# Token rounds of a gated block: how the router's logits are multiplied, where the routing values lie, and the order of TensorE and GpSimd

### Which function is being tuned?

```python
    x = x + jnp.tanh(g_xattn[0]) * conv_memory(ctx_1024, layernorm(x))
    x = x + jnp.tanh(g_ffn[0]) * mx_linear(layernorm(x))       # blocks of 32, grid of FP6 E2M3
    x = x + jnp.tanh(g_xattn[1]) * cross_attention(layernorm(x), ctx_1024)   # 77 keys
    x = x + jnp.tanh(g_ffn[1]) * moe(layernorm(x))

    # mx_linear
    scales = max(max|block| / 7.5, eps); q = nearest_on_grid(block / scales)
    out = (q * scales) @ wd.T + bias
    # cross_attention
    Up = relu(passage @ U_w.T); Uq = D_param * relu(question @ U_w.T)
    out = softmax(Up @ Uq.T) @ rep
    # moe: 8 experts, 512 -> 2048 -> 512, capacity 1.25 * tokens / 8
    probs = softmax(t @ Wr); idx = argmax(probs); pmax = max(probs)
    pos = rank of the token in its expert; kept = pos < cap
    out = where(kept, expert(idx, t), t) * where(kept, pmax, 1)
```

### Which lines change?

The router's product is turned around: the weights' 16 columns (high and low parts of 8 experts) become the stationary operand and the 512 tokens of the group the moving one, so 8 matmuls of 512 columns replace 32 of 16 columns. The result `p_lT` (16 x 512) is copied to SBUF by ScalarE (`lT`) and turned back by four small transposes (`turn_logits`) behind `project(2)`. The sums of the logits are formed in one reduction over four parts (`lq`), and `lg`, `rw` and `rd` lie in a PSUM bank. GpSimd's dequantising waits for all four tiles of `q8`, no longer tile by tile. On TensorE `linear(2)` stands ahead of the transposes of `al` and `linear(3)` ahead of `attend(0)`; VectorE's and ScalarE's lists are reordered with it.

```diff
+        p_lT = bank[1][0:2 * E, :]
...
+        lg = rw = o_banks[0][:, 0:T * E].rearrange("p (j e) -> p j e", j=T)
+        rd = o_banks[0][:, T * E:2 * T * E].rearrange("p (j e) -> p j e", j=T)
...
-        lb, lg, rsc = (small(n, T, E) for n in ("lb", "lg", "rsc"))
+        lT = tb("lT", [2 * E, G], F32)
+        lq = small("lq", T, 4, E)
...
                 if a is not None:
+
+                    wait(pool, v_q, T * (a + 1))
+                    settled(pool)
                     for j in range(T):
-
-                        wait(pool, v_q, T * a + j + 1)
-                        settled(pool)
                         pool.tensor_tensor(n1[:, j, :].rearrange("p (n c) -> p n c", c=BLK),
                                            q8[:, j, :].rearrange("p (n c) -> p n c", c=BLK),
                                            s64[:, j, :].unsqueeze(2).to_broadcast([P, NB, BLK]),
...
                 if final(d):
                     chances()
+                if a is not None:
+                    rstd("b", a)
                 if d is not None:
                     wait(act, p_ca, d + 1)
                     wait(act, p_co, T * d)
                     wait(act, p_lb, d)
                     act.activation(alT_hi[:, :], b_s[0:L, :], ACT.Copy).then_inc(a_th, 1)
                 if a is not None:
-                    rstd("b", a)
                     wait(act, v_ln["b"], LN * (a + 1))
                     wait(act, p_bt, T * a)
...
+                if c is not None:
+                    wait(act, p_lt, c + 1)
+                    wait(act, p_la, c)
+                    act.activation(lT[:, :], p_lT, ACT.Copy).then_inc(a_lt, 1)
...
-                def logits(j):
-
-                    if j == 0:
-                        wait(pe, v_la, c)
-                    js = slice(j * P, j * P + P)
-                    for k in range(KB):
-                        for part in (x2T_hi, x2T_lo):
-                            last = pe.matmul(q_la[:, j, :], part[:, k, js], wr_hl[:, k, :], start=(k == 0 and part is x2T_hi),
-                                             stop=(k == KB - 1 and part is x2T_lo), skip_group_check=True)
-                    if j == T - 1:
-                        last.then_inc(p_la, 1)
+                def logits(k):
+
+                    if k == 0 and b is not None:
+                        wait(pe, v_x2, T * b + 3)
+                    for part in (x2T_hi, x2T_lo):
+                        last = pe.matmul(p_lT, wr_hl[:, k, :], part[:, k, :], start=(k == 0 and part is x2T_hi),
+                                         stop=(k == KB - 1 and part is x2T_lo))
+                    if k == KB - 1:
+                        last.then_inc(p_lt, 1)
+
+                def turn_logits():
+                    if c is None:
+                        return
+                    wait(pe, a_lt, c + 1)
+                    wait(pe, v_la, c)
+                    for j in range(T):
+                        last = pe.transpose(q_la[:, j, :], lT[:, j * P:j * P + P], ident[0:2 * E, 0:2 * E])
+                    last.then_inc(p_la, 1)
...
                 if draining:
                     project(0)
+                linear(2)
                 if d is not None:
                     for j in range(T):
                         wait(pe, a_al, T * d + j + 1)
                         last = pe.transpose(b_s[0:L, j * P:j * P + P], al[:, j, :], ident[:, :])
                     last.then_inc(p_ca, 1)
-                linear(2)
                 if draining:
                     project(1, logits)
+                linear(3)
                 attend(0)
-                linear(3)
                 attend(1)
                 if not draining:
                     project(0)
                     project(1, logits)
                 attend(3)
                 project(2)
+                turn_logits()
                 turn_quantised(0)
                 turn_quantised(1)
                 project(3)
...
                     shift("b", a)
+                if not final(d):
+                    scaled_logits()
+                add_linear(2)
                 if d is not None:
                     wait(dve, a_th, d + 1)
                     dve.tensor_tensor(alT_lo[:, :], b_s[0:L, :], alT_hi[:, :].bitcast(F32), ALU.subtract).then_inc(v_tl, 1)
                     dve.reciprocal(srd[:, :], ssm[:, :]).then_inc(v_sm, 1)
                     wait(dve, v_sm, 3 * d + 3)
                     dve.tensor_scalar(scf[:, :], srd[:, :], gx[:, ds(d, 1)], None, ALU.mult).then_inc(v_scf, 1)
-                if not final(d):
-                    scaled_logits()
-                    if not final(e):
-                        scale_of_y()
+                if not final(d) and not final(e):
+                    scale_of_y()
+                if d is not None and not final(c) and not final(d):
+                    positions()
                 if final(c):
                     routed()
-                add_linear(2)
                 add_attention(0)
                 late_stats(0)
                 if final(e):
                     routed()
                     scale_of_y()
                 elif d is not None and not final(c) and not final(d):
-                    positions()
                     routed()
                 add_linear(3)
                 add_attention(1)
...
                     wait(dve, p_lb, d + 1)
                     if c is not None:
                         wait(dve, p_la, c + 1)
-                    dve.tensor_reduce(lb[:, :, :], two_parts(q_lb), AX.X, ALU.add).then_inc(v_r, 1)
-                    wait(dve, v_r, 8 * d + 1)
-                    dve.tensor_tensor(lb[:, :, :], lb[:, :, :], per_expert(scf), ALU.mult).then_inc(v_r, 1)
-                    wait(dve, v_r, 8 * d + 2)
+                    dve.tensor_tensor(parts_at(0), q_lb[:, :, :], per_expert(scf, 2 * E), ALU.mult).then_inc(v_r, 1)
+                    wait(dve, v_r, 7 * d + 1)
                     wait(dve, v_la, d + 1)
-                    dve.tensor_tensor(lg[:, :, :], lb[:, :, :], la[:, :, :], ALU.add).then_inc(v_r, 1)
+                    dve.tensor_reduce(lg[:, :, :], lq[:, :, :, :].rearrange("p j w e -> p j e w"), AX.X,
+                                      ALU.add).then_inc(v_r, 1)
                 if c is not None:
                     wait(dve, p_la, c + 1)
                     if d is not None:
-                        wait(dve, v_r, 8 * d + 3)
-                    dve.tensor_reduce(la[:, :, :], two_parts(q_la), AX.X, ALU.add).then_inc(v_la, 1)
+                        wait(dve, v_r, 7 * d + 2)
+                    dve.tensor_copy(parts_at(2), q_la[:, :, :]).then_inc(v_la, 1)
                 if d is not None:
-                    wait(dve, v_r, 8 * d + 3)
+                    wait(dve, v_r, 7 * d + 2)
                     dve.tensor_reduce(rmx[:, :], lg[:, :, :], AX.X, ALU.max).then_inc(v_r, 1)
-                    wait(dve, v_r, 8 * d + 4)
+                    wait(dve, v_r, 7 * d + 3)
                     dve.tensor_tensor(rd[:, :, :], lg[:, :, :], per_expert(rmx), ALU.subtract).then_inc(v_r, 1)
-                    wait(dve, v_r, 8 * d + 5)
+                    wait(dve, v_r, 7 * d + 4)
 
```

More of the change, by code:

```diff
@@ L143, in flamingo_two_layers @@
         wr_hl, cwr = tb("wr_hl", [P, KB, 2 * E], F32R), tb("cwr", [L, B, 2 * E], F32R)
-        la = small("la", T, E)
         sum_c, nm_c, sq_c, rs_c = small("sum_c", T), small("nm_c", T), small("sq_c", T), small("rs_c", T * T)
@@ L148, in flamingo_two_layers @@
         smx, nbx, ssm, srd, scf = (small(n, T) for n in ("smx", "nbx", "ssm", "srd", "scf"))
-        rmx, rd, re_, rsum, rp = small("rmx", T), small("rd", T, E), small("re_", T, E), small("rsum", T), small("rp", T)
-        rw, rwm, oh, ohb = small("rw", T, E), small("rwm", T), small("oh", T, E), small("ohb", T, E, dt=BF16)
+        rmx, rsc, re_, rsum, rp = small("rmx", T), small("rsc", T, E), small("re_", T, E), small("rsum", T), small("rp", T)
+        rwm, oh, ohb = small("rwm", T), small("oh", T, E), small("ohb", T, E, dt=BF16)
         cntb = small("cntb", E, dt=BF16)
@@ L155, in flamingo_two_layers @@
         pay = small("pay", T, 2)
-        inputs_end, smalls_end = 2 * KB * CN * 4, smalls_size[0]
-        assert smalls_end >= inputs_end
+        inputs_end = 2 * KB * CN * 4
+        tb("smalls_room", [P, inputs_end // 4 + 2 * NC - smalls_size[0] // 4], F32)
+        assert smalls_size[0] == inputs_end + 2 * NC * 4
         with nc.sbuf_tensor("stage", [P, RING, 2, D], F32) as stage:
@@ L179, in flamingo_two_layers @@
         g_u, g_x1, g_xb, g_xd, g_y = (sem("g_" + n) for n in ("u", "x1", "xb", "xd", "y"))
[L181 to L185, removed]
+        a_n1, a_bh, a_sq, a_ch, a_uh, a_st, a_al, a_th, a_tt, a_sd, a_re, a_mc, a_md, a_lt = (
+            sem("a_" + n) for n in ("n1", "bh", "sq", "ch", "uh", "st", "al", "th", "tt", "sd", "re", "mc", "md", "lt"))
+        p_bt, p_bm, p_ct, p_cu, p_cs, p_cr, p_ca, p_co, p_la, p_lb, p_dp, p_lt = (
```

(28 more changed lines are left out.)

### Where does the old version spend its time?

The page is one execution under the profiler, slowest core; times in us unless marked ns, Lnnn a source line. Parts: engine busy times, 40 slices in busy tenths (PEclk is TensorE's granted clock), DMA queues, the critical chain, the costliest instruction groups (busy, mean ns, idle before and its releaser), DMA issues.

```text
span 2077.6 us, 35395 instructions
## 1 busy us (share of the span) xinstructions
PE 1945.7 (94%) x11276; PEld 1681.7 (81%) x11277; DVE 982.1 (47%) x2270; ACT 733.9 (35%) x1691; POOL 776.7 (37%) x803
## 2 busy tenths in 40 slices
PE   4589999999999939999999999999999999999997
PEld 2568787787788728989889998999898898899986
DVE  3678999999998472333311142114224124112331
ACT  2235656656656442332411142114214114211231
POOL 0556576676674232342411142114305115211250
PEclk9589999999999959999999999999999999999999
DMA  6221343353343464341510043004305104300220
GB/s 198 98 88 43 138 174 120 130 172 117 138 163 102 162 209 123 97 142 42 168 42 30 30 143 94 30 30 141 108 16 180 36 30 154 95 30 30 75 87 11
DMA packets 152270, 208.81 MB, mean 101 GB/s; under 512 B 12830, under 2 KB 78622, under 8 KB 152197
## 3 DMA queue, kind: packets, MB, share of 16 engines
q1 hardware_dynamic: 111125, 114.14, 17.4%
q0 software_dynamic: 15728, 43.38, 6.9%
q10 hardware_dynamic: 25344, 50.33, 6.7%
HBM read 140.98 MB, written 68.37 MB: 101 GB/s over the span
## 4 chain that ended last, share of the span: by engine, by line
PE 82%; DVE 7%; issue 3%; DVEq 1%; ACT 1%; POOL 1%; POOLq 0%; ACTq 0%
PE bank L785 24%; PE bank L793 23%; PE bank L1469 9%; PE bank L1398 7%; PE bank L733 6%; PE bank L753 6%; PE bank L1450 2%; DVE x2T_lo L1788 1%; PE bank L711 1%; PE bank L742 1%; PE bank L1406 1%; DVE lg L1903 1%; DVE xdT_lo L1788 1%; DVE lb L1900 1%; DVE rd L1913 0%
## 5 line engine op out<-in xcount | busy, mean ns | idle before, releaser
L893 DVE SCALAR_TENSOR_TENSOR hT_lo<-bank,hT_hi 128x256 fp32r<-128x256 f32 x352 | 149.3, 424 | 671.4 <-ACT hT_hi L661 669.6
L661 ACT ACTIVATE hT_hi<-bank 128x256 fp32r<-128x256 f32 x352 | 135.1, 384 | 748.3 <-PE bank L785 733.5
L785 PE MATMUL bank<-inT_hi,w_lo 128*128 128x256 f32 x1408 | 398.5, 283 | 0.0
L785 PE MATMUL bank<-inT_lo,w_hi 128*128 128x256 f32 x1408 | 398.3, 283 | 0.0
L785 PE MATMUL bank<-inT_hi,w_hi 128*128 128x256 f32 x1408 | 396.9, 282 | 0.6 <-DVEq L941 0.6
L785 PEld LDWEIGHTS bank<-inT_hi,w_hi 128*128 128x128 f32 x1408 | 269.0, 191 | 14.3 <-DVEq L941 1.0
L793 PE MATMUL bank<-w_hi,hT_hi 128*128 128x512 f32 x704 | 279.9, 398 | 0.0
L785 PEld LDWEIGHTS bank<-inT_lo,w_hi 128*128 128x128 f32 x1408 | 269.0, 191 | 12.0
L793 PE MATMUL bank<-w_lo,hT_hi 128*128 128x512 f32 x704 | 277.7, 394 | 0.0
L793 PE MATMUL bank<-w_hi,hT_lo 128*128 128x512 f32 x704 | 274.1, 389 | 0.0
L785 PEld LDWEIGHTS bank<-inT_hi,w_lo 128*128 128x128 f32 x1408 | 269.0, 191 | 0.0
(11 more groups left out here) (312 smaller groups left out, 4019.2 us busy)
## 6 DMA issues: line engine op xcount, KB each, us to landing
stage<-in_L_ffn_W_dram SPq DMA_DIRECT2D x256, 256.0 KB, 3.1
X<-in_x_dram SPq DMA_DIRECT2D x16, 1024.0 KB, 5.3
t_d<-tt ACTq DMA_DIRECT2D x16, 1024.0 KB
x_d<-x ACTq DMA_DIRECT2D x16, 1024.0 KB
out_dram<-y ACTq DMA_DIRECT2D x16, 1024.0 KB, 8.4
xs<-in_x_dram SPq DMA_DIRECT2D x16, 768.0 KB
cw_a<-in_L_xattn_conv_w_dram SPq DMA_DIRECT2D x2, 1024.0 KB, 17.5
cw_b<-in_L_xattn_conv_w_dram SPq DMA_DIRECT2D x2, 1024.0 KB, 19.7
```

The source lines that it names most:

```text
L661: act.activation(hT_hi[:, f % 4, :], hb[f % 4][:, 0:CN], ACT.Relu).then_inc(e_hh, 1)
L785: last = pe.matmul(hb[f % 4][:, 0:CN], l[:, k, fs], r[:, k, :], start=(n == 0), stop=(n == 3 * KB - 1))
L893: dve.scalar_tensor_tensor(out=hT_lo[:, f % 4, :], in0=hb[f % 4][:, 0:CN], scalar=0.0, in1=hT_hi[:, f % 4, :].bitcast(F32), op0=ALU.max, o ...
```

### What were the times without the change?

| what | value |
|---|---|
| time, median of 3 runs | 2079.48 us (2077.41 to 2081.95) |
| profiled execution, its own time | 2079.27 us |
| profiled execution, span | 2077.6 us |
| TensorE (PE) busy, whole span | 1945.7 us (94%) |
| 300 to 600 us (steady rounds): TensorE busy | 291.5 of 300 us, granted clock 1.00 |
| the same stretch: VectorE (DVE) busy | 274.8 of 300 us |
| the same stretch: GpSimd (POOL) busy | 195.8 of 300 us |
| the same stretch: ScalarE (ACT) busy | 177.4 of 300 us |

### Did it help?

Run time stayed within half a per cent, down by 0.16%.

The changed kernel took 2077.11 us (median of 20 runs, 2075.34 to 2079.30) against 2079.94 us (median of 20, 2077.16 to 2083.92). The ratio is 0.9984, with a 95% interval of 0.9977 to 0.9991: faster by 2.8 us, not by 36. The profiled execution took 2079.30 us, the longest of the 20, and spans 2077.6 us, the same span as before: the traces show where time moved, but not the 2.8 us between the medians.

A forecast was written before the change was run, and what follows sets the result against it. The prediction took TensorE, nearly always busy, to bound the token rounds: 1.2 + 2.1 - 0.6 = 2.7 us per round over 16 rounds, first and last gaining less, about 36 us. It forecast 2044 us, range 2032 to 2063.

The forecast's parts named there:

- VectorE gets room and keeps up, and the new waits cost about 0.6 us per round: Token rounds: `lg`-like steps free some 2.4 us, `q` 1 to 1.5; new waits at dequantising and `linear(3)` cost 0.6.
- TensorE is nearly always busy and paces the rounds, so what it saves is gained: Token rounds: TensorE pauses only for the softmax chain behind a nearly full VectorE; its savings sum to 2.7 us per round.
- The turned router product removes 1.2 us of TensorE's work per round: Logits on TensorE: 3.5 us per round become 1.9 plus an estimated 0.4 for small transposes, 1.2 us less.
- The new order hides 2.1 us of TensorE's waits: TensorE's weight loads for `al` and `alT_lo` wait 2.1 us per round; a 2.8 us linear product ahead hides nearly all.
- The dequantising, started later, costs new waits: GpSimd's dequantising starts about 2 us later, close to its use by the transposes; with `linear(3)`, 0.6 us per round allowed.
- The experts' stage is unchanged: The experts' stage, most of the kernel's time, was expected to stay as it was.

### Why was the prediction wrong?

Forecast were 2044 us and a range of 2032 to 2063; 2077.1 us was measured. The direction was right, the size off by a factor of thirteen (36 against 2.8 us).

**The cause of the outcome.** The change made a steady round, one pass of the token pipeline, only 0.29 us shorter (38.65 to 38.36 us). VectorE's list sets the round of the changed kernel, and what the change freed on VectorE was given back on VectorE. It gained 4.4 us (1.72 in the quantising `q`, 2.38 in the routing's steps, 0.30 between) and lost 4.1. Of these, 2.9 us are stretches in which small instructions that the diff doesn't touch, with inputs in SBUF only, are held by GpSimd's instructions that VectorE now meets: scale and offset of the first norm (`a_sc` 164 to 1112 ns, `nb_a` 155 to 1153) and the experts' token counts (`cntb` 164 to 1243, `counts` 168 to 751). The other 1.2 us are mostly a wait for the first attention, which now stands behind the fourth linear product. Two edits show the first part: with the counting steps given an input in PSUM a round fell to 37.25 us (2068.05 us in all), and with GpSimd's bias addition cut to 32 of 512 columns, and VectorE's list unchanged, to 36.04 us. The second part was shown by putting the old order back alone: 37.23 us, 2065.29 us in all. On top of that the experts' stage lost 5.6 us, because the change had moved its tiles by 128 bytes per partition; that is as much as the token rounds had gained by its start.

Point by point:

- *VectorE gets room and keeps up, and the new waits cost about 0.6 us per round.* This is the step that failed. The room was forecast as 3.4 to 3.9 us (2.4 in three routing steps, 1 to 1.5 in `q`), and 2.38 and 1.72 us came; reading them as contention with GpSimd was right too. But the price was 4.1 us and not 0.6, and it fell on VectorE's list (holds by GpSimd and the wait for the first attention), while I looked for new waits on TensorE. What was missing is that the contention belongs to the moment and not to the instruction: GpSimd's work between the first `q` and the next `smx` (the maximum in front of the softmax) shrank by 1.2 us only, in the dequantising, to 17 us, and the next VectorE instructions with inputs in SBUF came under it.
- *TensorE is nearly always busy and paces the rounds, so what it saves is gained.* Half right. In the kernel before, the chain of waits lay on TensorE for 22.2 us of a round, but VectorE waited only 0.9 us a round for other engines, so it had no more than that to give while its list stayed as long. In the changed kernel TensorE had room: with the old router product put back it had 1.3 us more to do, and the round stayed at 38.38 us against 38.36. The kernel before was itself not edited, so that it had little room is read from its trace, not shown by a run.
- *The turned router product removes 1.2 us of TensorE's work per round.* Right as work: 1.3 us. In the steady rounds it became TensorE's waiting.
- *The new order hides 2.1 us of TensorE's waits.* They vanished, and 2.5 us of others came, all for VectorE. The price on VectorE made the order a loss: without it a round took 1.1 us less.
- *The dequantising, started later, costs new waits.* It cost next to nothing: started tile by tile again, a round took 38.09 us, 0.27 less.
- *The experts' stage is unchanged.* Its instructions were, its time was not: a block took 46.25 us in place of 45.98, and with the tiles back at their old addresses it took 45.98 again and the kernel 2073.70 us.

### What carries over to other kernels?

Where two engines are both above 90% busy, add up the lists of both and the waits between them: a saving on one counts only as far as the other can follow, and the rest turns into waits. When a short instruction is slow because GpSimd holds VectorE, making that one instruction immune can move the hold to the next instruction that isn't; change GpSimd's work or the whole run of instructions beneath it. And when a change alters the size of small tiles, look whether it has moved the tiles of a stage that it doesn't touch.

### What did the runs show of the hardware?

- A held VectorE instruction ends where an instruction of GpSimd's ends (`nb_a` at 543.77 us, the last bias addition at 543.74), and whether one is held depends on the phase. `ohb`, the one-hot in bf16, took 0.17 us in one round and 1.35 in another of the same kernel, and `nb_a` 1.30 us in the changed kernel but 0.15 with the old order, where `a_m` took 0.8 us instead. The changed kernel has steady rounds of 38.4, 36.9 and 39.2 us.
- GpSimd is slowed too: its dequantising took 1335 ns per tile beside `q`, and 1047 ns when it waited for all four. Both engines' instructions gained from being kept apart (`q` 1107 to 682 ns), and the round still did not.
- Moving the experts' tiles by 128 bytes per partition changed the pace of identical matmuls by 0.6% (45.98 against 46.25 us per block). The run with the padding shows that the addresses do it; which tile matters, and why, was not tried.
